# Counts two visits ahead, issued before the projected columns at a change of head pair

### Which function is being tuned?

```python
xp = (x @ W).reshape(N, H, C)
a_src = jnp.einsum('nhc,hc->nh', xp, att_src)
a_dst = jnp.einsum('nhc,hc->nh', xp, att_dst)
e = jax.nn.leaky_relu(a_src[src] + a_dst[dst], NEG_SLOPE)
m = jax.ops.segment_max(e, dst, num_segments=N)
ee = jnp.exp(e - m[dst])
z = jax.ops.segment_sum(ee, dst, num_segments=N)
alpha = ee / z[dst]
msgs = xp[src] * alpha[:, :, None]
out = jax.ops.segment_sum(msgs, dst, num_segments=N)
out = out.reshape(N, H * C) + bias
return jax.nn.relu(out)
```

### What was edited?

At the first visit of a new pair, the counts due two visits later are no longer issued after the columns of both heads. They are issued one iteration earlier in program order, ahead of the columns of the pair's first head. Nothing else moves, and every other load keeps its place.

```diff
                     r = RUN_OF[v]
                     if v > 0 and RUN_FIRST[r] == v:
                         load_xp(r, 1)
-                    if v + 2 < NV:
+                    if v + 2 < NV and v not in RUN_FIRST[1:]:
                         load_counts(v + 2)
                     if v + 2 in RUN_FIRST[1:]:
                         for j in range(2):
...
                     if v + 1 < NV:
                         load_rest(v + 1)
                     if v + 1 in RUN_FIRST[1:]:
+                        if v + 3 < NV:
+                            load_counts(v + 3)
                         load_xp(RUN_OF[v + 1], 0)
```

### What does the profiler show before the change?

How to read it: one execution, slowest core, us unless ns; L and a number is a source line. 1 busy time by engine, 2 the same in 40 slices (tenths; PEclk the granted TensorE clock), 3 DMA queues, 4 the chain that set the end, 5 groups by cost and what they waited for, 6 DMA issues and landing times. The chain is left out here.

```text
span 4285.5 us, 52165 instructions
## 1 busy us (share of the span) xinstructions
PE 3890.9 (91%) x18567; PEld 3195.5 (75%) x18567; DVE 2581.2 (60%) x3763; ACT 1414.9 (33%) x1444; POOL 1564.6 (37%) x614
## 2 busy tenths in 40 slices
PE   5999599999999999995999996997996998997899
PEld 3667588887888888883888884886885776776787
DVE  6998687887887887865444443554443333333544
ACT  1111466665665666652222221001112222222100
POOL 0466798997988888202333330000000000000000
PEclk8999899999999999996999998998998998999999
DMA  8665645236254647544232326884224666764322
GB/s 246 100 70 64 120 79 98 50 70 119 43 98 79 124 89 139 128 89 137 83 91 78 91 70 181 237 237 133 86 86 106 116 109 133 118 111 96 105 85 68
DMA packets 518830, 467.12 MB, mean 109 GB/s; under 512 B 371741, under 2 KB 422043, under 8 KB 516647
## 3 DMA queue, kind: packets, MB, share of 16 engines
q1 hardware_dynamic: 341846, 463.66, 44.9%
q0 software_dynamic: 176800, 1.07, 4.8%
HBM read 341.14 MB, written 122.53 MB: 108 GB/s over the span
## 5 line engine op out<-in xcount | busy, mean ns | idle before, releaser
L1343 POOL DMA_INDIRECT counts<-gat_add,gat_cell x425 | 1306.6, 3074 | 431.3 <-issue 273.4
L1416 PE MATMUL gat_acc<-gat_xp,gat_flipped 125*125 125x257 f32 x5000 | 1231.3, 383 | 3.1 <-ACT gat_flipped L1001 2.1
L1416 PEld LDWEIGHTS gat_acc<-gat_xp,gat_flipped 125*125 125x125 f32 x5000 | 884.9, 190 | 109.0 <-ACT gat_flipped L1001 3.6
L1001 ACT ACTIVATE gat_flipped<-gat_turned 125x375 f32<-125x375 f32 (+1 forms) x800 | 372.8, 494 | 515.3 <-PE gat_turned L1404 515.3
L1404 PEld LDWEIGHTS gat_turned<-ident,gat_wt 125*125 125x125 f32 x2500 | 401.1, 190 | 148.9 <-DVE gat_wt L1263 57.7
L1404 PE MATMUL gat_turned<-ident,gat_wt 125*125 125x125 f32 x2500 | 408.0, 275 | 96.0 <-DVE gat_wt L1263 96.0
L1256 DVE SCALAR_TENSOR_TENSOR gat_wt<-gat_wt 125x3125 f32<-125x3125 f32 x100 | 341.5, 3415 | 112.0 <-ACT gat_wt L989 111.9
L444 POOL TENSOR_TENSOR exp_x_rstd<-exp_x_var,exp_x_minus_half 125x1 f32<-125x1 f32 x25 | 13.6, 542 | 987.4 <-DVE exp_x_var L426 987.4
L1845 PE MATMUL prop_acc<-prop_hh,prop_c_hi 125*125 125x512 f32 x1250 | 311.0, 405 | 67.1 <-ACT prop_hh L1785 55.7
L1263 DVE TENSOR_TENSOR gat_wt<-gat_wt,gat_cnt 125x1625 f32<-125x1625 f32 x200 | 347.7, 1780 | 6.5 <-ACT gat_wt L995 6.5
L1241 DVE CUSTOM_DVE_ANT_0 gat_wt<-gat_srow,gat_gone 125x3125 f32<-125x3125 f32 x100 | 341.1, 3411 | 7.6 <-DMA gat_srow<-score_rows 1.3
(11 more groups left out here) (209 smaller groups left out, 5754.2 us busy)
## 6 DMA issues: line engine op xcount, KB each, us to landing
gat_cnt<-counts SPq DMA_DIRECT2D x50, 683.6 KB
prop_cnt<-counts SPq DMA_DIRECT2D x50, 683.6 KB
gat_xp<-xp SPq DMA_DIRECT2D x15, 1456.0 KB
gat_xp<-xp SPq DMA_DIRECT2D x15, 1344.0 KB
gat_srow<-score_rows SPq DMA_DIRECT2D x14, 1367.2 KB
val_cnt<-counts SPq DMA_DIRECT2D x25, 683.6 KB
counts<-gat_eye SPq DMA_DIRECT2D x5, 2735.2 KB
gat_x<-in_x SPq DMA_DIRECT2D x25, 448.0 KB
```

The source lines that it names most:

```text
L1001: nc.scalar.activation(flipped[:, c % BUFS, 0:CHUNKS[c], :], turned[0:P, c % BUFS, 0:CHUNKS[c], 0:P], ACT.Copy).then_inc(chunk_flipped, 1)
L1343: nc.gpsimd.indirect_dma_start(counts, bass.IndirectOffsetOnAxis(cell[:, q:q + 1], 0), add[:, q:q + 1], None, compute_op=ALU.add).then_inc ...
L1416: last = nc.tensor.matmul(acc[0:P, j, 0:C + 1], flipped[:, c % BUFS, b - START[c], :], xps[j][:, b, :], start=(b == 0), stop=(b == NB - 1))
```

### How long did it take before?

| what | us |
|---|---|
| time, median of 3 runs (lowest to highest) | 4287.07 (4282.19 to 4294.26) |
| the profiled execution: time, span | 4287.29, 4285.5 |
| TensorE matmuls busy over the span | 3890.9 |
| first to last product of this stage (L1416), start in the span | 485.1 to 1920.6 |
| first to last indirect transfer of the scatter (L1343), start in the span | 127.2 to 1741.0 |
| columns of visit 40's pair, first head: issued | 1617.5 |
| the same, second head: issued | 1631.1 |
| counts of visit 42, behind them: issued | 1640.5 |
| counts of visit 43: issued | 1674.3 |

### What happened to the run time?

The edit saved 0.77% of the run time.

The changed kernel takes 4254.96 us (median of 6 runs, 4241.51 to 4268.91) where the kernel before takes 4289.76 us (6 runs, 4282.19 to 4294.26): a ratio of 0.9923, 95% interval 0.9901 to 0.9945. By the ratio it is 33 us faster (4289.76 x 0.0077; the medians lie 34.8 us apart), three times the 10 us forecast, and beyond the low end of the range.

A forecast was written before the change was run, and what follows sets the result against it. TensorE was taken to set the pace where the change acts, with the scatter's fixed pace capping the gain. 4287 us less 2 for five changes and 8 for the last gave 4277 us, range 4264 to 4287 us.

The forecast's parts named there:

- a change of pair costs TensorE 10.0 us: First layer's attention: at each change of head pair TensorE loses 29 x 56/162 = 10.0 us, idle time and lower clock together.
- the holds for the scatter take back a part: First-layer attention: the queue already stands 129.2 us in six holds for the scatter, so most gain should not reach the end.
- five changes are cut to 2 us: Changes before the counts taken at 1680.4 us: their some 50 us shrink to about 2 us, the scatter keeping its own pace.
- the last change keeps 8 of its 10 us: The change behind that point, with the 11.1 us wait at 1772.3: keeps 10.0 us, less 2 us for columns behind a hold.
- the way to slower: At the two latest such changes the scatter's hold delays the columns, TensorE waits for them: 4293 us; chance of slower 0.08.
- the holds would give way with the rest and bring 4235 us: Holds for the scatter in the first layer's attention move earlier with the rest: near 4235 us, held unlikely, no chance given.

The follow-up runs named there:

- the second trace of the changed kernel: The changed kernel unaltered, run and profiled again beside the kernel before on one chip: 4260.38 us, ratio 0.9934; the profiled execution took 4275.4 us.

### Why was the prediction wrong in its size?

**That a change of pair costs TensorE 10.0 us: right.** Without any hold, the two orders lie 62.2 us apart (4286.1 and 4223.9 us), 10.4 us for each of six changes. The traces agree: at the first change TensorE issued 106 instructions in 29 us at a granted clock of 0.82, and now 162 at 1.00.

**That the holds for the scatter take back a part: right in kind.** A hold is a place where SyncE's queue waits until the scatter has counted a block. With the holds the same change is worth 33 us in one comparison and 28 us in a second (ratios 0.9923 and 0.9934). The changed kernel ends when the scatter lets it: of two traced executions, one whose last indirect transfer was issued 34.8 us later had a span 33.8 us longer.

**That five changes are cut to 2 us, because the scatter issues its last transfer at 1741 us whatever TensorE does: wrong. This is the step that failed.** With only these five made, the kernel took 4285.0 us against 4313.2 (ratio 0.9939, 26 us less), and the scatter needed 1201.1 us from its 111th transfer to its last; with only the last change made, on the same chip and from nearly the same start, it needed 1230.9. This is the main cause of the measured outcome: the scatter, on which the end hangs, was 25 to 30 us quicker. VectorE's stops at the changes of pair gave way to stops at the holds, and in a stop at a hold the scatter catches up; that accounts for all 25 us in one trace and for 25 of 30 in another, but for only 9 of 29 us in the third. Both halves are needed. With the new order but VectorE's stops put back, the kernel took 4286.0 us against 4282.0, no gain; with the new order and no holds the scatter needed 1241.5 us. GpSimd's time for one indirect transfer goes with what VectorE does beside it. Here is the scatter in a quiet stretch of the kernel before, with VectorE at work (start, duration, engine; idle before it at the end):

```profile
752.72 3.89 POOL L1343 DMA_INDIRECT counts<-gat_add,gat_cell  x1 [0.30 <-issue]
756.91 4.07 POOL L1343 DMA_INDIRECT counts<-gat_add,gat_cell  x1 [0.30 <-issue]
761.29 3.54 POOL L1343 DMA_INDIRECT counts<-gat_add,gat_cell  x1 [0.30 <-issue]
765.13 5.01 POOL L1343 DMA_INDIRECT counts<-gat_add,gat_cell  x1 [0.30 <-issue]
```

And here at the stop of its first change of pair, where VectorE is idle from 690.1 to 702.0 us:

```profile
692.25 1.99 POOL L1343 DMA_INDIRECT counts<-gat_add,gat_cell  x1 [4.06 <-issue]
694.54 1.99 POOL L1343 DMA_INDIRECT counts<-gat_add,gat_cell  x1 [0.30 <-issue]
698.59 2.00 POOL L1343 DMA_INDIRECT counts<-gat_add,gat_cell  x1 [2.06 <-DMA counts<-gat_add,gat_cell]
```

With VectorE idle a transfer takes GpSimd 1.99 us and not 3.5; TensorE and ScalarE were at work in these stretches too (11.4 and 8.5 us of the 11.9 here). But at a change some 6 MB of columns are on their way at that moment, and the DMA engines move 212 to 242 GB/s in the five stops of this kind; the scatter may not go on before its earlier transfers have landed, and it spends the time won on waiting for them. The 13 transfers inside these five stops are 3.70 us apart on average, hardly better than the 3.93 beside VectorE's work. At a hold the queues are quieter, 93 to 128 GB/s in the four longest of the second trace of the changed kernel. This is one of them, VectorE idle from 1200.4 to 1214.3 us:

```profile
1204.80 1.99 POOL L1345 DMA_INDIRECT counts<-gat_add,gat_cell  x1 [0.30 <-issue]
1207.09 1.98 POOL L1345 DMA_INDIRECT counts<-gat_add,gat_cell  x1 [0.30 <-issue]
1209.38 1.99 POOL L1345 DMA_INDIRECT counts<-gat_add,gat_cell  x1 [0.30 <-issue]
1211.67 1.99 POOL L1345 DMA_INDIRECT counts<-gat_add,gat_cell  x1 [0.30 <-issue]
```

That is one in 2.29 us. Summed over all stops, with the transfers on their edges, and against 3.93 us for each, the scatter of the kernel before lost 8.5 us at its five changes and won 3.8 us at its one stop of over 4 us at a hold. In the second trace of the changed kernel it won 22.5 us at six holds and lost 2.0 us where TensorE waited for columns. The difference is the 25 us by which it was quicker from its 111th transfer on (1214.6 against 1239.8). Of the 29.8 us between the kernel with only the last and that with only the first five changes, the same sum gives 25.2. So the end of a hold was not a fixed date: it came earlier where VectorE had waited at the holds before it and not at the changes. In the first trace of the changed kernel this explains 9 us of the 29 by which it was quicker; the other 20 are transfers beside VectorE's work, 3.87 us apart and not 3.93, and their cause is open.

**That issuing the counts first might by itself be what speeds the scatter, a reading formed after the result: not borne out.** With VectorE's stops put back the new order gained nothing, and without holds the scatter was no quicker than in the kernel before (1241.5 us against 1239.8). It is quick only where the stops are gone and the holds are there.

**That the last change keeps 8 of its 10 us: too much by the traces, about 5 us.** With only that one made, the ratio was 0.9997 (0.9983 to 1.0011), at most 7 us. The traces are finer: from the scatter's last transfer to the stage's last product it is 179.6 us in the kernel before and 179.9 us with only the first five changes, and 174.8, 175.1 and 175.0 us in the three traces with the last change made. What takes off at least a part of the rest was named in the prediction as the way to slower: the columns now stand behind a hold. In the second trace of the changed kernel the queue is let go at 1732.8 us, the columns follow at once, and TensorE waits for them:

```profile
1746.29 3.76 PE L1418 MATMUL gat_acc<-gat_xp,gat_flipped 125*125 125x257 f32 x8 [4.74 <-DMA gat_xp<-xp]
```

These 4.7 us, and 5.1 and 5.6 us of the same kind at visit 40 in the two traces, are the price of the new place in the queue; each is smaller than the wait for weighted rows that went, 6.8 us on average in the kernel before (96.0 less the first 41.6, over eight).

**That the holds would give way with the rest and bring 4235 us was held unlikely: the truth lay between.** In the two traces of the changed kernel the scatter was 25 and 29 us quicker from its 111th transfer on, where the five changes offered 50 us. The forecast had only the two ends, fixed or free, and nothing for a scatter that answers.

### What carries over to other kernels?

When a gain is to be capped by another engine's progress, ask first whether that progress depends on the very idle time that the change moves. Here the producer, GpSimd's scatter, took 1.99 us for a transfer while its consumer VectorE was idle and 3.5 us beside it, so its date in the old trace was not a wall. Ask also what else is under way in the idle time: in the stops with some 6 MB of columns in flight the scatter won nothing, and lost 8.5 us over five. Small loads that are needed soon went best ahead of large ones in the queue, 10.4 us a time without holds; where they sit behind a hold, they delay the large ones too, and about 5 us of that was left.

### What was not expected of the hardware?

An indirect transfer takes GpSimd 1.99 us with VectorE idle and 3.5 us on average beside its passes, up to 5.3 us for a single one in the kernel before. In the projection part, ahead of the attention, the first 80 take 2.0 us each. The start of the scatter's stretch beside the attention differs from one execution to the next by 31 us in the same kernel (490.1 and 521.3 us at the 111th transfer), and the changed kernel's times spread over 27 and 25 us in two sets of six runs, where the kernel before spread over 12 us in six runs and 19 us in fifteen. Where the spread of the start comes from is not known.
